# Scoring a chunk of queries against 384 keys at once in windowed attention fused with a gated feed-forward

## The edit

A chunk of 128 queries lies in two neighbouring windows, so it meets two ranges of 256 keys that overlap by 128. In every group of 64 units, the 48 in the middle are reordered so that units u and u + 1 are the same chunk and heads in its two windows. Their scores are one set of four matmuls over 384 keys, one bank for each, in all four score banks; these wait for the exponentials of both units before. The maxima become one reduction to three partial maxima of 128 keys, and a small minimum of neighbouring ones that yields both units' values. The exponentials of a unit read its 256 of the 384 columns. Four units of values now cover two windows, so they are eight matmuls of 256 columns in place of four of 512, and a quad whose two windows lie in different buffers of `a_sb` (4 of the 12 in the middle of a group) is evicted in two pieces. In the first 64 units, the second unit of a pair starts one beat after the first, and pairs are 3.75 beats apart on average; the other units keep their beats. Waits for query chunks and attention rows follow the new order.

```diff
@@ -104,11 +104,30 @@
 NB = len(BEATS)
 NU = 256
 NQD = NU // 4
+
+
+def unit(u):
+
+
+    g, r = divmod(u, 64)
+    if MERGED(u):
+        return 4 * g + (r - 8) // 16 + r % 2, 1 - r % 2, ((r - 8) % 16) // 2
+    return 4 * g + 3 * (r // 56), r // 56, r % 8
+
+
+MERGED = lambda u: 8 <= u % 64 < 56
+PAIRED = lambda u: u >= 64 or MERGED(u)
 RL, RA, RT = 3, 6, 7
+CM_OF = {u: 1 + sum(MERGED(x) for x in range(0, u, 2)) for u in range(0, NU, 2)}
+CHUNK = lambda u: unit(u)[0] + unit(u)[1]
+Q_LAST = {pi: max(u for u in range(NU) if CHUNK(u) // 2 == pi) for pi in range(9)}
+A_DONE = [1 + max(u // 4 for u in range(NU) if unit(u)[0] // 2 == hh) for hh in range(8)]
 LV = lambda q: {14: 13, 15: 11, 31: 13}.get(q, 16)
 def ub(u):
+    if MERGED(u) and u < 64:
+        return (15 * (u - u % 2)) // 8 + (3 * (u % 2)) // 2
     if u < 64:
         return (15 * u) // 8
     return 121 + (49 * (u - u % 2 - 64)) // 20 + 2 * (u % 2)
@@ -119,7 +138,7 @@
     U_AT.setdefault(ub(_u), []).append(_u)
 SCORES_AT = {}
 for _u in range(NU):
-    SCORES_AT.setdefault(ub(_u - 1) if _u >= 64 and _u % 2 else ub(_u), []).append(_u)
+    SCORES_AT.setdefault(ub(_u - 1) if PAIRED(_u) and _u % 2 else ub(_u), []).append(_u)
 V_AT = {}
 for _q in range(NQD):
     _b = ub(4 * _q + 3) + LV(_q)
@@ -250,6 +269,7 @@
         rstd = sb("rstd", [128, 49], F32)
         nmr = sb("nmr", [128, 49], F32)
         negm = sb("negm", [128, 4, 4], F32)
+        cmax = sb("cmax", [128, 2, 4, 3], F32)
         zs = sb("zs", [128, 4, 4], F32)
         rz = sb("rz", [128, 4, 4], F32)
@@ -290,10 +310,17 @@
         lv_sb = sb("lv_sb", [1, 256], F32, over=o_xt)
-        ps = [ctx.enter_context(nc.psum_tensor(f"ps{i}", [128, 2, 512], F32)) for i in range(4)]
+        ps_all = ctx.enter_context(nc.psum_tensor("ps_all", [128, 8, 512], F32))
+        ps = [ps_all[:, 2 * i:2 * i + 2, :] for i in range(4)]
         aux_bank = lambda n: ps[3][:, n % 2, :]
         ring_bank = lambda r: (ps[3], ps[3], ps[2], ps[2])[r % 4][:, r % 2, :]
-        score_ps = lambda u: ps[u % 2][:].rearrange("p h (a k) -> p h a k", k=256)
+        merged_ps = lambda p, h: ps_all[:, 2 * p + h, 0:384]
+
+        def score_ps(u):
+            if MERGED(u):
+                k0 = 128 * (u % 2)
+                return ps_all[:, 0:4, k0:k0 + 256].rearrange("q (a h) k -> q h a k", h=2)
+            return ps[u % 2].rearrange("p h (a k) -> p h a k", k=256)
         s_const = mksem("s_const")
@@ -336,6 +363,7 @@
         s_ox = mksem("s_ox")
         s_s = mksem("s_s")
         s_mx = mksem("s_mx")
+        s_cm = mksem("s_cm")
         s_p = mksem("s_p")
         s_rz = mksem("s_rz")
         s_pl = mksem("s_pl")
@@ -346,8 +374,6 @@
         rows_of = lambda ch: (x_attn[ch * 128:(ch + 1) * 128, :] if ch < ACH
                               else x_ffn[(ch - ACH) * 128:(ch - ACH + 1) * 128, :])
-
-        unit = lambda u: (u // 16, (u // 8) % 2, u % 8)
         rows_beat = lambda ch: 160 * ((ch - NP1) // 8) + 90 + 7 * ((ch - NP1) % 8)
         ROWS_AT = {rows_beat(ch): ch for ch in range(NP1, 49)}
@@ -406,7 +432,7 @@
                 def load_q(pi):
                     await_q(pi)
-                    e.wait_ge(s_s, (4 * (pi - 2) + 2) * 8 + 8)
+                    e.wait_ge(s_s, Q_LAST[pi - 2] + 1)
                     for part in range(4):
                         load_q_part(pi, part)
@@ -495,7 +521,7 @@
                         if b == GB(i) + 1 and STORED(i):
                             store_gu(i)
                     for pi in range(2, 9):
-                        if b == ub((4 * (pi - 2) + 2) * 8 + 7) + 2:
+                        if b == ub(Q_LAST[pi - 2]) + 2:
                             load_q(pi)
                     if b in ROWS_AT:
                         load_rows(ROWS_AT[b])
@@ -661,32 +687,50 @@
                 def scores(u):
                     n, qt, c = unit(u)
                     ch = n + qt
+                    if MERGED(u) and u % 2:
+                        return
                     if u < 2:
                         e.wait_ge(s_rv, NPB - 2 + u)
+                    elif MERGED(u) or MERGED(u - 2):
+                        e.wait_ge(s_p, u - u % 2)
                     else:
                         e.wait_ge(s_p, u - 1)
                     if u % 8 == 0:
                         e.wait_ge(s_q[(ch // 2) % 2], 64 * (ch // 4 + 1))
-                        for b in range((n + 1) // 4 + 1):
+                        for b in range(min(ch + 1, ACH - 1) // 4 + 1):
                             i = PB_OF[b, 8]
                             e.wait_ge(s_eo[i % 4], EO_AFTER[i])
                     for p in range(2):
                         for h in range(2):
-                            ins = e.matmul(score_ps(u)[:, h, p, :],
-                                           q_sb[(ch // 2) % 2][64 * h:64 * h + 64, p, c,
-                                                               128 * (ch % 2):128 * (ch % 2) + 128],
-                                           k_sb[64 * h:64 * h + 64, p, 128 * n:128 * n + 256],
-                                           start=(p == 0), stop=(p == 1))
+                            qs = q_sb[(ch // 2) % 2][64 * h:64 * h + 64, p, c, 128 * (ch % 2):128 * (ch % 2) + 128]
+                            if MERGED(u):
+                                ins = e.matmul(merged_ps(p, h), qs, k_sb[64 * h:64 * h + 64, p, 128 * n:128 * n + 384],
+                                               start=True, stop=True)
+                            else:
+                                ins = e.matmul(score_ps(u)[:, h, p, :], qs,
+                                               k_sb[64 * h:64 * h + 64, p, 128 * n:128 * n + 256],
+                                               start=(p == 0), stop=(p == 1))
                             if p == 1 and h == 1:
-                                ins.then_inc(s_s, 1)
+                                ins.then_inc(s_s, 2 if MERGED(u) else 1)
                 def values(qd):
-                    n = qd // 4
+                    n = unit(4 * qd)[0]
                     take_bank(RQ[qd])
                     for v in (2 * qd, 2 * qd + 1):
                         e.wait_ge(s_T[v % 3], 16 * (v // 3 + 1))
                     dst = ring_bank(RQ[qd])
                     src = dT[qd % 2][:].rearrange("p (u h k) q -> p u h k q", h=2, k=2)
+                    if MERGED(4 * qd):
+                        for w in range(2):
+                            for kb in range(2):
+                                for h in range(2):
+                                    ins = e.matmul(dst[64 * h:64 * h + 64, 256 * w:256 * w + 256],
+                                                   v_tm[:, n + w + kb, 64 * h:64 * h + 64],
+                                                   src[:, w::2, h, kb, :],
+                                                   start=(w == 0 and kb == 0), stop=(w == 1 and kb == 1))
+                                    if w == 1 and kb == 1 and h == 1:
+                                        ins.then_inc(s_av, 1)
+                        return
                     for kb in range(2):
                         for h in range(2):
                             ins = e.matmul(dst[64 * h:64 * h + 64, :], v_tm[:, n + kb, 64 * h:64 * h + 64],
@@ -735,7 +779,7 @@
                     if O_OF[b] == 0:
                         e.wait_ge(s_wo, 16)
                     if O_OF[b] % 8 == 0:
-                        e.wait_ge(s_ae, 8 * (hh + 1))
+                        e.wait_ge(s_ae, A_DONE[hh])
                     for c in range(8):
                         ins = e.matmul(ring_bank(RB[b][0]), wo_sb[:, m, c, :], a_sb[hh % 3][:, c, :],
                                        start=(c == 0), stop=(c == 7))
@@ -801,9 +845,24 @@
                                                ALU.mult, ALU.mult).then_inc(s_rv, 1)
                 def maxima(u):
+                    if MERGED(u):
+                        if u % 2 == 0:
+                            maxima_merged(u)
+                        return
                     e.wait_ge(s_s, u + 1)
                     e.tensor_reduce(negm[:, u % 4, :].rearrange("p (a b) -> p a b", b=2), score_ps(u),
                                     AX.X, ALU.max, negate=True).then_inc(s_mx, 1)
+
+                def maxima_merged(u):
+
+                    i = u // 2
+                    e.wait_ge(s_s, u + 2)
+                    e.tensor_reduce(cmax[:, i % 2].rearrange("q (h a) k -> q h a k", a=2),
+                                    ps_all[:, 0:4, 0:384].rearrange("q (a h) (k c) -> q h a k c", h=2, c=128),
+                                    AX.X, ALU.max, negate=True).then_inc(s_cm, 1)
+                    e.wait_ge(s_cm, CM_OF[u])
+                    e.tensor_tensor(negm[:, u % 4:u % 4 + 2, :], cmax[:, i % 2, :, 0:2].rearrange("q i w -> q w i"),
+                                    cmax[:, i % 2, :, 1:3].rearrange("q i w -> q w i"), ALU.min).then_inc(s_mx, 2)
                 def reciprocals(u):
                     e.wait_ge(s_p, u + 1)
```

(31 more changed lines are left out.)

## What the kernel has to compute

```python
# xn = layernorm(x), x [2, 16384, 1024]; q1, q2: 16 heads of 64; k1, k2, v: 2 heads, shared by 8
q1, k1 = _rope(q1, k1, sin, cos)
q2, k2 = _rope(q2, k2, sin, cos)
idx = jnp.arange(nw)[:, None] * (W // 2) + jnp.arange(W)[None, :]     # W = 256: windows overlap by half
def attn(qw, kw, vw):
    sc = jnp.einsum('bhnqd,bhnkd->bhnqk', qw, kw) * scale
    p = jax.nn.softmax(sc, axis=-1)
    return jnp.einsum('bhnqk,bhnkd->bhnqd', p, vw)
a = attn(win(q1), win(k1h), win(vh)) - lam * attn(win(q2), win(k2h), win(vh))
a = a.reshape(Bx, H, nw * W, D).transpose(0, 2, 1, 3).reshape(Bx, nw * W, E)[:, :Lx]
s = a @ Wout + bout
h = silu(xn @ wg.T) * (xn @ wu.T)           # integer weights, 3072 hidden, scaled by 1/127
return x + s * silu(h @ wd.T)
```

## The kernel as it stood

| | before |
|---|---|
| time, median of 3 runs | 1516.67 us (1466.84 to 1585.43) |
| the profiled execution: its time, span of its slowest core | 1475.23 us, 1473.7 us |
| TensorE matmul busy | 1408.2 us (96%) |
| VectorE, ScalarE, GpSimd busy | 931.6, 779.7, 792.9 us |
| matmuls of the scores, busy | 85.6 us |
| granted TensorE clock, slowest core | 0.988 |

### Its profile

One profiled execution on the slowest core, in us unless ns is written; L12 is line 12 of the kernel. 1 busy time (PEld: TensorE's weight loads), 2 busy tenths in 40 slices (PEclk: granted clock), 3 DMA queues, 4 the chain that ended last, 5 costly groups with the idle time before them and its releaser, 6 DMA issues.

```text
span 1473.7 us, 27074 instructions; the slowest of 8 cores (1454.8 to 1473.7 us)
## 1 busy us (share of the span) xinstructions
PE 1408.2 (96%) x7458; PEld 618.8 (42%) x7458; DVE 931.6 (63%) x1578; ACT 779.7 (53%) x2450; POOL 792.9 (54%) x1348
## 2 busy tenths in 40 slices
PE   4799789999998999999989999999999999999998
PEld 2355444444443444444434444444444444444443
DVE  4587567777775566666756666666666566766411
ACT  3123346767665555666645555566555556565310
POOL 4476665765666565554456654344566644444421
PEclk9999899999999999999999999999999999999999
DMA  9868866997998859898787845333897553431733
GB/s 224 178 157 203 189 129 97 155 163 122 170 211 200 196 171 195 170 165 168 176 225 188 229 112 119 99 101 94 174 250 209 141 130 101 101 98 40 205 120 125
DMA packets 274742, 232.18 MB, mean 158 GB/s; under 512 B 172833, under 2 KB 236066, under 8 KB 274594
## 3 DMA queue, kind: packets, MB, share of 16 engines
q1 hardware_dynamic: 233424, 182.96, 50.9%
q0 software_dynamic: 38720, 38.57, 18.6%
q10 hardware_dynamic: 2450, 8.92, 1.9%
HBM read 189.73 MB, written 44.56 MB: 159 GB/s over the span
## 4 chain that ended last, share of the span: by engine, by line
PE 73%; DMA 8%; DVE 5%; ACT 5%; issue 4%; SPq 3%; POOL 1%; DVEq 0%; POOLq 0%; ACTq 0%
PE ps L709 38%; PE ps L726 18%; PE ps L740 6%; PE ps L631 5%; PE ps L675 4%; ACT p_sb L948 3%; DMA xrow<-x_ffn 3%; DVE negm L805 3%; DMA w_pair<-wqk 2%; PE ps L692 2%; ACT th L936 1%; DMA scr_q<-eo 1%; DMA xrow<-x_attn 1%; SPq L457 1%; SPq L446 1%
## 5 line engine op out<-in xcount | busy, mean ns | idle before, releaser
L709 PE MATMUL ps<-xn_fm,wgu 128*128 128x512 bf16 x3072 | 689.9, 380 | 1.8 <-ACT a_sb L962 1.8
L948 ACT ACTIVATE p_sb<-ps,negm 128x256 bf16<-128x256 f32 x1024 | 473.6, 476 | 349.2 <-DVE negm L805 338.5
L562 POOL TENSOR_SCALAR p_sb<-p_sb,rz 128x256 bf16<-128x256 bf16 x512 | 251.1, 490 | 479.5 <-DVE rz L810 479.1
L709 PEld LDWEIGHTS ps<-xn_fm,wgu 128*128 128x128 bf16 x3072 | 288.9, 98 | 371.3 <-issue 44.4
L805 DVE TENSOR_REDUCE negm<-ps 128x4 f32<-128x1024 f32 x256 | 311.3, 1216 | 76.5 <-PE ps L675 76.4
L726 PE MATMUL ps<-h_sb,wd_sb 128*128 128x512 bf16 x1536 | 352.2, 382 | 0.0
L564 POOL TENSOR_SCALAR p_sb<-p_sb,rz,lamt 128x256 bf16<-128x256 bf16 x512 | 292.6, 571 | 0.0
L936 ACT ACTIVATE th<-ps,zbias 128x512 f32<-128x512 f32 x256 | 176.9, 691 | 143.7 <-PE ps L726 87.0
L823 DVE SCALAR_TENSOR_TENSOR hu<-th,ps 128x512 bf16<-128x512 f32 x192 | 131.4, 684 | 176.2 <-ACT th L936 175.2
L726 PEld LDWEIGHTS ps<-h_sb,wd_sb 128*128 128x128 bf16 x1536 | 146.8, 98 | 186.7 <-issue 20.3
L948 ACT ACTIVATION_READ_ACCUMULATOR p_sb<-ps,negm 128x1 f32 x1024 | 211.4, 206 | 0.0
(11 more groups left out here) (51 smaller groups left out, 627.0 us busy)
## 6 DMA issues: line engine op xcount, KB each, us to landing
wd_sb<-scr_wd SPq DMA_DIRECT2D x43, 768.0 KB, 5.9
wgu<-wgu_i POOLq DMA_DIRECT2D x48, 512.0 KB, 7.6
wgu<-scr_gu SPq DMA_DIRECT2D x48, 512.0 KB, 3.8
xt<-x_res SPq DMA_DIRECT2D x64, 256.0 KB, 4.1
out<-xt SPq DMA_DIRECT2D x64, 256.0 KB, 3.2
xrow<-x_ffn SPq DMA_DIRECT2D x24, 512.0 KB, 5.2
scr_gu<-wgu SPq DMA_DIRECT2D x24, 512.0 KB, 4.5
scr_q<-eo SPq DMA_DIRECT2D x32, 256.0 KB, 8.0
```

The source lines that it names most:

```text
L562: e.tensor_scalar(p_sb[r][:, h, 0, :], p_sb[r][:, h, 0, :], rz[:, r, 2 * h:2 * h + 1], CY, ALU.mult, ALU.mult)
L709: ins = e.matmul(ring_bank(RB[b][0]), wgu[WS[i]][:, 8 * up + k, :], xn_fm[:, k, 512 * half:512 * half + 512], start=(k == 0), stop=(k == 7))
L948: ins = e.activation(p_sb[u % 4][:, h, p, :], score_ps(u)[:, h, p, :], AF.Exp, bias=negm[:, u % 4, i:i + 1], scale=1.0, accum_out=zs[:, u ...
```

## Timing with the edit

The kernel now needs 1.9% more time.

| | before | after |
|---|---|---|
| time, median of 5 runs each | 1474.76 us | 1501.24 us |
| ratio to before | | 1.0187 (95%: 1.0152 to 1.0223) |
| the profiled execution: time, span of the slowest core | 1475.23, 1473.7 us | 1495.47, 1493.9 us |
| first score to first output projection of the first group | 204.8 us | 232.2 us |
| from there to the last group's first output projection | 945.2 us | 945.9 us |

The kernel became slower by 1.9%. The medians of before stand on more runs than the table ahead of the prediction had; one run after and two before were disturbed, and the ratio leaves them out. The lower rows are medians of the eight cores, read from the starts of the score and output-projection matmuls in the two timelines; the second stretch is the sum of its three groups' medians. The work ahead of the first score took 197.4 us before and 196.6 us after.

A forecast was written before the change was run, and what follows sets the result against it. The prediction took TensorE to bound the kernel: 1475 - 16 (scores) + 3 (values) + 6 (waits in six gaps) = 1468 us from the profiled execution, put at 1463 us because the fastest run before was 1467 us; range 1440 to 1500 us.

The forecast's parts named there:

- this chain: First 64 units: a merged pair's scores, maxima, eight exponentials and often a tanh run without overlap, about 7.0 us and some handing over.
- the term it charged: First 64 units: six gaps of three beats, TensorE back after 5.9 us, cost 1 us each, 6 us in all.
- a beat as 1.82 us: TensorE's beat length, by which it returns after 7.7 us at four beats and 5.9 us at three.
- the cost of the four-beat gaps: First 64 units: no cost charged where pairs are four beats apart, as TensorE comes back after 7.7 us, the chain about 7.0 us.
- The saving: TensorE's own work: 16 us saved on scores of 96 merged pairs, 3 us added for 48 quads of values.
- A merged pair took 0.50 us, not the forecast 0.45 us: TensorE's scores: 0.45 us for a merged pair against 0.62 us, saving 0.17 us in each of 96 pairs.
- the eight matmuls of values: TensorE's quad of values: 0.06 us more than 0.62 us, for 48 quads 3 us.
- That the chain would bind in the first 64 units and not in the later pairs: Waits: the chain costs 6 us in the first 64 units; later pairs, about five beats apart, have slack and change little.
- The way named as the strongest to the other side: First group: the serial chain exceeds TensorE's period in all 24 pairs, by 1.5 us each, 36 us, ending at 1498 us.
- The reduction's size: VectorE's maxima of a merged pair: one reduction of about 1.8 us in place of two of 1216 ns.

## Review

### Why the prediction was wrong

**The main cause.** A merged pair (two units of the same queries and heads, scored by four matmuls over 384 keys) is a serial chain, and in the first 64 units this chain, with the eviction that stands behind it in ScalarE's queue, is longer than the beats it was given. The stretch from the first score to the first output projection, where most of these units lie, took 232.2 us in place of 204.8 us, and the rest of the kernel the same as before. The scores of a pair fill all four banks, so they cannot start before the last exponential of the pair ahead, and the next exponential not before the one long reduction is done. In the kernel before, a unit's scores waited only for the unit two before it: on its slowest core they started before the exponentials of the unit ahead had ended in 33 of 52 units of this stretch. ScalarE stood still for maxima there too, before 44 of 53 units, but TensorE did not: its waits came to 3.2 us (median of the cores). A unit of before, whose scores start while ScalarE is at the unit ahead:

```profile
...
301.61 0.47 ACT L948 ACTIVATE p_sb<-ps,negm 128x256 bf16<-128x256 f32 x1 [0.97 <-DVE negm L805]
301.88 0.39 PE L675 MATMUL ps<-k_sb,q_sb 64*128 64x256 bf16 x4
...
```

After the change the chain is 3.28 us from scores to the first exponential and 4.13 us of exponentials, pairs came every 8.89 us, and TensorE's waits came to 31.8 us. With the maxima taken over a quarter of the keys, the reduction cut from 1756 to 555 ns, 24.3 of the 27.4 us came back; with the merge undone in these units and the pairs kept, 15 us at the median core and 20 us where no transpose was late; with the first 64 units as before, all of it.

**The forecast named this chain, and the term it charged held.** It put the chain at 7.0 us and some handing over, and charged 6 us in all, 1 us for each gap between pairs that is three beats long, one gap in four. On the slowest core the scores waited 6.8 us in these six gaps. In part that was luck, for two sizes behind the term were off. From scores to the first exponential it had 2.45 us and not 3.28 us, because VectorE reaches the reduction 1.06 us after the scores start on the mean (0.6 us at best), behind products of the feed-forward, where the forecast had 0.45 us. And it took a beat as 1.82 us, from a timeline row of 16 matmuls in 3.63 us; 32 of them took 7.08 us, so two more beats add 3.45 us, and a beat is 1.73 us. Four beats with their scores and without a wait take 7.45 us from pair to pair, as here after the change, and three take 5.72 us, read where the reduction was short:

```profile
...
287.09 0.50 PE L707 MATMUL ps_all<-k_sb,q_sb 64*128 64x384 bf16 x4
287.52 7.08 PE L753 MATMUL ps_all<-xn_fm,wgu 128*128 128x512 bf16 x32
294.54 0.50 PE L707 MATMUL ps_all<-k_sb,q_sb 64*128 64x384 bf16 x4
...
```

The mean chain of 7.41 us, with 0.24 us of handing back, is longer than either; with these sizes the working of the forecast gives 1.9 us for each of the six gaps, 11.6 us. But the chain varies: four gaps of this core with four beats and nothing else passed in 7.45 us without a wait, where it was 6.5 to 7.0 us.

**The step that failed: the forecast put the cost of the four-beat gaps at nothing.** It held TensorE's return after 7.7 us against the end of the exponentials alone, and left out what stands behind them. ScalarE's queue holds the eviction of a quad (the values of four units) behind the eight exponentials of a pair, and in one pair of the slowest core the eviction ended 8.56 us after the scores had started. TensorE needs the PSUM bank of that quad three beats after it multiplied the values, and it waited there for 20.4 us; on the slowest core that was eleven waits, ten of them in four-beat gaps. These waits are not a cause apart from the chain: with the evictions moved ahead of the exponentials the wait at the scores rose from 11.0 to 22.3 us, and the stretch fell by 8 us only, while with the short reduction the waits for evictions fell from 20.4 to 4.9 us.

**The granted clock fell too.** In the first stretch it was 0.978 against 0.996 before (medians of the cores). On the slowest core it stood at 1.00 from 204 to 360 us and at 0.91 from 360 to 416 us, where TensorE fell three times, for 3.41 us each, to half of its clock, the level of 1.2 GHz, each time within 1.1 us of the end of a wait for an eviction. The beats there took 2.54 to 3.47 us in place of 1.89 us:

```profile
...
372.72 2.54 PE L753 MATMUL ps_all<-xn_fm,wgu 128*128 128x512 bf16 x8 [2.12 <-ACT a_sb L1033]
...
391.06 3.47 PE L753 MATMUL ps_all<-xn_fm,wgu 128*128 128x512 bf16 x8 [2.51 <-ACT a_sb L1033]
...
410.88 3.14 PE L753 MATMUL ps_all<-xn_fm,wgu 128*128 128x512 bf16 x8 [2.62 <-ACT a_sb L1033]
...
```

Another wait of such a length, 2.36 us until 320.45 us, was not followed by a fall. Over the stretch the missing share of the clock adds up to 5.1 us against 0.9 us before (estimates from the clock records, medians of the cores). So TensorE's busy time, which the slower beats lengthen, fell by 1.0 us only; the growth of the waits by 28.6 us makes up the loss.

**The saving was sized too high, and waits took it in the later groups.** The forecast was 13 us net of TensorE's own work. A merged pair took 0.50 us, not the forecast 0.45 us, against 0.62 us for two units; the eight matmuls of values cost 0.01 us more, not 0.06 us. TensorE was busy for 1.0 us less in this first stretch and 7.1 us less in the later groups. But those groups took 945.9 us against 945.2 us, because their waits rose too: at the scores from 7.6 to 11.6 us, for evictions from 3.2 to 7.9 us (medians of the cores). TensorE's waits there after the change, on the slowest core:

```profile
...
PE ps_all L710 <- ACT p_sb L1007: 11.5, 6, 3.9
PE ps_all L753 <- ACT a_sb L1033: 4.0, 6, 0.8
PE ps_all L753 <- ACT a_sb L1028: 2.8, 5, 0.7
PE ps_all L784 <- ACT a_sb L1022: 1.2, 1, 1.2
...
```

L784 is the output projection. At the scores it is the units scored singly (L710) that wait, between the blocks of merged pairs; no merged pair waits there. Why those waits rose was not tested. With the evictions ahead of the exponentials these groups took 935.4 us, with the short reduction 930.7 us: the saving was there, and the waits had used it up.

**What was right.** That the chain would bind in the first 64 units and not in the later pairs, 4.9 beats apart, came out in the net: the later groups lost 0.7 us. But by the forecast's prices they were to gain 10 us. The way named as the strongest to the other side was that the chain is longer than TensorE's period in all 24 pairs of the first group, by 1.5 us each. It came near the size, 27.4 us / 24 = 1.1 us, and only half the way: in several four-beat gaps the chain alone still fitted, and most of the waiting was at the ring bank. It should have been the likelier case: by the forecast's own figures 7.0 us and the handing over, against 7.7 us, left no room for anything else in ScalarE's queue.

**The reduction's size** was forecast at about 1.8 us and took 1.756 us: 384, 1024 and 1536 elements took 555, 1216 and 1756 ns. The Trainium skill, page "VectorE: DVE Perf Modes", section on the TRN2 errata, gives 120 cycles and one for each element at 0.96 GHz for PSUM sources. An estimate by it is 525, 1192 and 1725 ns, 24 to 31 ns under the three measured, so the trace agrees. The Trainium skill, page "PSUM — Partial Sum Buffer", section "PSUM bank collisions raise a hardware error", says that two engines must not be in one bank and quadrant at once, reads included; no run here shows it.

### What to carry to other kernels

Merging two small steps that had buffers of their own saves work on the engine, and takes away the overlap between the neighbours: add up the chain of one merged step, with the queue ahead of each engine in it, and hold it against the period that the schedule leaves. Here a chain of 7.65 us, with the handing back, met periods of 5.72 and 7.45 us. Look also for what else stands in the late engine's queue: here TensorE waited 20.4 us for evictions that held a matmul bank, and 11.0 us at the scores. Moving them ahead gave back 8 us of the 27.4 us, and shortening the chain, by a reduction that leaves three quarters of the keys out, 24.3 us.

### What the runs showed of the hardware

Score matmuls that use half of the rows each (64 of 128) cost slightly more than in proportion to their columns when there are fewer and longer ones: eight of 256 columns took 0.62 us and four of 384 columns 0.50 us, that is 78 and 125 ns for one, 1.6 times for 1.5 times the columns. So half the instructions with three quarters of the columns saved a fifth, a little less than the columns.
